# Quantised projection interleaved with attention, part of the softmax sums on VectorE, and Q of four heads moved between x blocks

**Profile.** How to read it: one execution, slowest core, us unless ns; L and a number is a source line. 1 busy time by engine, 2 the same in 40 slices (tenths; PEclk the granted TensorE clock), 3 DMA queues, 4 the chain that set the end, 5 groups by cost and what they waited for, 6 DMA issues and landing times.

```text
span 1786.2 us, 25897 instructions; the slowest of 8 cores (1781.8 to 1786.2 us)
## 1 busy us (share of the span) xinstructions
PE 1723.0 (96%) x9524; PEld 886.9 (50%) x9524; DVE 619.5 (35%) x864; ACT 494.0 (28%) x961; POOL 55.2 (3%) x105
## 2 busy tenths in 40 slices
PE   2789999999999999999999999999999999999999
PEld 2668655555555555544444444444444444444444
DVE  6865166544433444334531221221212212122120
ACT  3434355656666665565600000000000000000000
POOL 0000000000000000000000000000000000000000
PEclk8989999999999999999999999999999999999999
DMA  9994523322122122212235656556555565565640
GB/s 272 265 240 159 95 49 60 60 48 48 33 40 48 30 43 48 44 29 48 48 84 109 127 105 130 121 98 132 106 121 121 105 136 113 104 130 104 129 96 24
DMA packets 32952, 174.11 MB, mean 97 GB/s; under 512 B 3904, under 2 KB 8000, under 8 KB 16320
## 3 DMA queue, kind: packets, MB, share of 16 engines
q0 software_dynamic: 14256, 102.83, 35.1%
q1 hardware_dynamic: 18576, 69.62, 11.0%
HBM read 258.48 MB, written 16.78 MB: 154 GB/s over the span
## 4 chain that ended last, share of the span: by engine, by line
PE 93%; DMA 4%; DVE 1%; issue 0%; ACT 0%; DVEq 0%; SPq 0%; ACTq 0%
PE ps_o L706 25%; PE ps_o L715 25%; PE ps_q L647 22%; PE ps_av L679 6%; PE ps_sc L663 6%; PE ps_sum L679 5%; DMA xblk<-x 4%; PE ps_q L604 2%; PE psA_k L591 2%; PE psA_v L591 2%; PE psA_tr L573 1%; DVE lnst L356 1%; DVE xn_tm L375 0%; ACT vtmp L471 0%; ACT expb L536 0%
## 5 line engine op out<-in xcount | busy, mean ns | idle before, releaser
L647 PE MATMUL ps_q<-xnt,ring_s 128*128 128x512 bf16 x1792 | 498.4, 380 | 0.0
L536 ACT ACTIVATE expb<-ps_sc,bias_s 128x128 bf16<-128x128 f32 (+3 forms) x787 | 385.9, 502 | 271.3 <-PE ps_sc L663 266.1
L715 PE MATMUL ps_o<-qat,ring_s 128*128 128x512 bf16 x2048 | 447.2, 379 | 0.0
L706 PE MATMUL ps_o<-xnt,ring_s 128*128 128x512 bf16 x2048 | 447.2, 379 | 0.0
L706 PEld LDWEIGHTS ps_o<-xnt,ring_s 128*128 128x128 bf16 x2048 | 200.6, 98 | 241.2
L715 PEld LDWEIGHTS ps_o<-qat,ring_s 128*128 128x128 bf16 x2048 | 200.1, 98 | 241.9
L457 DVE TENSOR_TENSOR outst<-ps_o,xt_s 128x512 f32<-128x512 f32 x64 | 41.2, 686 | 706.4 <-PE ps_o L715 706.4
L400 DVE RECIPROCAL recb<-ps_sum 128x128 f32<-128x128 f32 x256 | 223.7, 920 | 42.4 <-PE ps_sum L679 42.0
L647 PEld LDWEIGHTS ps_q<-xnt,ring_s 128*128 128x128 bf16 x1792 | 168.0, 98 | 119.7 <-issue 0.3
L679 PE MATMUL ps_av<-expb,vt 128*128 128x512 bf16 (+3 forms) x756 | 212.4, 293 | 2.7 <-DVE expb L412 2.5
L663 PE MATMUL ps_sc<-qat,kt 128*128 128x128 bf16 (+3 forms) x700 | 212.1, 303 | 1.7 <-ACT vt L475 0.8
(11 more groups left out here) (41 smaller groups left out, 392.0 us busy)
## 6 DMA issues: line engine op xcount, KB each, us to landing
xblk<-x SPq DMA_DIRECT2D x32, 1024.0 KB, 15.9
ring_s<-wqi POOLq DMA_DIRECT2D x32, 1024.0 KB, 11.6
ring_s<-wo POOLq DMA_DIRECT2D x32, 1024.0 KB, 9.8
ring_s<-wq POOLq DMA_DIRECT2D x31, 1024.0 KB, 9.8
xt_s<-xt SPq DMA_DIRECT2D x32, 512.0 KB, 12.1
out<-outst SPq DMA_DIRECT2D x32, 512.0 KB, 11.6
wkv_s<-wkv POOLq DMA_DIRECT2D x1, 2048.0 KB, 21.3
scl<-scales SPq DMA_DIRECT2D x32, 64.0 KB, 11.3
```

What stands on the lines that cost most here:

```text
L536: ins = e.activation(expb[:, T % ESLOTS * 512 + a * 128:T % ESLOTS * 512 + b * 128], ps_sc[:, T % 2 * 512 + a * 128:T % 2 * 512 + b * 128] ...
L647: ins = e.matmul(ps_q[:, c * 512:(c + 1) * 512], panel(h)[:, dt * 128:(dt + 1) * 128], xnt[:, dt * 1024 + c * 512:dt * 1024 + (c + 1) * 51 ...
L706: ins = e.matmul(ps_o[:, p0 + c * 512:p0 + (c + 1) * 512], panel(nf)[:, dt * 128:(dt + 1) * 128], xnt[:, dt * 1024 + c * 512:dt * 1024 + ( ...
L715: ins = e.matmul(ps_o[:, p0 + c * 512:p0 + (c + 1) * 512], panel(no)[:, h * 128:(h + 1) * 128], qat[:, h * 1024 + c * 512:h * 1024 + (c + ...
```

**Old kernel.**

| | value |
|---|---|
| time, median of 3 runs | 1788.05 us (1787.73 to 1788.51) |
| time of the profiled execution, all cores | 1787.78 us |
| its span on the slowest core | 1786.2 us (cores 1781.8 to 1786.2) |
| TensorE busy | 1723.0 us, 96% |
| VectorE busy | 619.5 us, 35%; of it masks 55.9 us (x256), normalising 44.1 us (x64) |
| ScalarE busy | 494.0 us, 28%; exp 385.9 us |
| score matmuls | the first start between 210 and 215 us, the last end between 895 and 900 us |
| sum-pass matmuls | 756 recorded, 212.4 us |
| DMA | 154 GB/s of HBM reads over the span; engines 98% busy in the first 100 us |
| granted TensorE clock | 0.988 of full speed on the slowest core |

**Task.**

```python
def reference(L0_attn_hidden_states, L0_attn_Wq, L0_attn_Wkv, L0_attn_Wo, L0_ffn_w_q, L0_ffn_scales):
    x = L0_attn_hidden_states                       # (4, 2048, 4096) float32
    xn = _layernorm(x, axis=-1)
    x = x + _L0_attn_ref(xn, L0_attn_Wq, L0_attn_Wkv, L0_attn_Wo) + _L0_ffn_ref(xn, L0_ffn_w_q, L0_ffn_scales)
    return x
# _L0_attn_ref: 32 query heads of 128, one key/value head, causal, ALiBi bias, softmax, output projection Wo
        q = (hidden_states @ Wq).reshape(B, S, nh, hd)
        kv = hidden_states @ Wkv
        k, v = (kv[..., :hd], kv[..., hd:])
        scores = jnp.einsum('bqhd,bkd->bhqk', q, k) * scale
        scores = jnp.where(causal[None, None], scores + bias[None], -jnp.inf)
        probs = jax.nn.softmax(scores, axis=-1)
        attn = jnp.einsum('bhqk,bkd->bqhd', probs, v)
        out = attn.reshape(B, S, H) @ Wo
# _L0_ffn_ref: one projection with weights in blocks of 32 with a scale each
        q = w_q.astype(jnp.float32) - 128.0
        W = (q.reshape(O, I // BLOCK, BLOCK) * scales[:, :, None]).reshape(O, I)
        return jnp.einsum('bsi,oi->bso', A, W)
```

**Change tried.**

1. The 32 panels of the quantised projection are taken through TensorE between the attention tiles, together with Q of heads 4 to 31 (`FILL` is the order, `FILL_DONE` how many fill matmuls are done by each tile). VectorE adds x to each result, and it is kept in DRAM (`part`) until the last stage, which holds only the Wo matmuls and adds it back.
2. For units 32 to 62 (heads 16 to 31 without the last unit) the ones pass is left out. VectorE adds the probability tiles in float32, merges two accumulators, splits the result into two bf16 parts, and TensorE sums these with two matmuls for each unit.
3. `LAG` is 3 instead of 2. A panel is dequantised in four parts, and reciprocals and normalising are placed at fixed distances after a unit.
4. In stage one, the last parts of Q of heads 0 to 3 stand behind the transposes of x blocks 7 and 8, and the K/V weights are loaded one block later.

```diff
-LAG = 2
+LAG = 3
 SPAN_MAX = 54.0
 UNDERFLOW = 104.0
+VECTOR_SUMS = (32, 63)
...
+def fill_plan():
+
+
+
+    n_panels = NH - UPFRONT + 32
+    need, own = [], []
+    for t in TILES:
+        unit = UNITS[t["u"]]
+        blocks, length = t["hi"] - t["lo"], unit["last"] + 1 - unit["first"]
+        scalar = sum(0.26 + 0.107 * (b - a) for a, b, _ in t["segs"])
+        vector = (0.22 if t["diag"] is not None else 0.0) + 4.4 / length
+        if summed_by_vector(t["u"]):
+            vector += 0.06 + 0.135 * blocks + 1.8 / length
+        need.append(max(scalar, vector))
+        own.append((2 if summed_by_vector(t["u"]) else 3) * 0.054 * blocks)
...
+    order, n_q, n_f = [], 0, 0
+    for i in range(n_panels):
+        q_left = NH - UPFRONT - n_q
+        due = any(end(min(i + 1 + k, n_panels - 1)) > first_tile[UPFRONT + n_q + k] - 3 for k in range(q_left))
+        if n_f == 32 or (q_left and due):
+            order.append(("q", UPFRONT + n_q))
+            n_q += 1
+        else:
+            order.append(("f", n_f))
+            n_f += 1
...
+    part_d = nc.dram_tensor("part", [D, 1024], F32, kind="Internal").ap()
...
             2: [("q", 0, 1, 1), ("q", 1, 0, 1), ("q", 1, 1, 1)],
             3: [("q", 0, 2, 1), ("q", 1, 2, 1), ("q", 2, 0, 2)],
-            4: [("q", 0, 3, 1), ("q", 1, 3, 1), ("q", 2, 2, 2)],
-            5: [("kv", 4), ("kv", 0), ("vt", 4), ("kv", 1), ("vt", 0)],
-            6: [("kv", 5), ("vt", 1), ("kv", 2), ("vt", 5), ("q", 3, 0, 2), ("vt", 2)],
-            7: [("kv", 6), ("kv", 3), ("vt", 6), ("q", 3, 2, 2), ("vt", 3)],
-            8: [("kv", 7), ("vt", 7)],
+            5: [("kv", 0), ("kv", 4), ("vt", 0), ("kv", 1), ("vt", 4)],
+            6: [("kv", 5), ("vt", 1), ("kv", 2), ("vt", 5)],
+            7: [("kv", 6), ("vt", 2), ("kv", 3), ("vt", 6)],
+            8: [("kv", 7), ("vt", 3), ("vt", 7)],
+        }
+
+        between_blocks = {
+            7: [("q", 0, 3, 1), ("q", 1, 3, 1), ("q", 2, 2, 2)],
+            8: [("q", 3, 0, 2), ("q", 3, 2, 2)],
         }
 
...
+            if g == 3:
+                share += [(j, 0, job_matmuls(j)) for j in between_blocks.get(t, [])]
...
+        quarter_tile = {(ob, part): chunk_tile(2 * FILL.index(("f", ob))) - 8 + part
+                        for ob in range(32) for part in range(4)}
...
+            for n in range(64):
+                ob, c = n // 2, n % 2
+                e.wait_ge(sem["fev"], n + 1)
+                e.dma_start(out=part_d[ob * 128:(ob + 1) * 128, c * 512:(c + 1) * 512],
+                            in_=fst[:, c * 512:(c + 1) * 512]).then_inc(sem[f"fst{c}"], 16)
+                if ob + 1 < 32:
+                    e.dma_start(out=xtf[:, c * 512:(c + 1) * 512],
+                                in_=xt_d[(ob + 1) * 128:(ob + 2) * 128, c * 512:(c + 1) * 512]).then_inc(
+                                    sem[f"xt{c}"], 16)
+                if c == 1 and ob + 3 < 32:
+                    e.wait_ge(sem["deq"], 4 * (ob + 1))
+                    e.dma_start(out=scl[:, ob % 3 * 128:(ob % 3 + 1) * 128],
+                                in_=scales_d[ob + 3]).then_inc(sem[f"sc{ob % 3}"], 16)
+
+            for c in range(2):
+                e.wait_ge(sem[f"fst{c}"], 32 * 16)
...
-            e.wait_ge(sem["xld11"], 3 * 16)
+            e.wait_ge(sem["q0mm"], q0_count(0))
+            e.dma_start(out=panel(3), in_=panel_source(3)).then_inc(ring_landed(3)[0], 16)
+            e.wait_ge(sem["xld21"], 3 * 16)
             e.dma_start(out=wkv[:], in_=wkv_d).then_inc(sem["wkv"], 16)
             e.dma_start(out=masks[:], in_=masks_d).then_inc(sem["masks"], 16)
-            for n in range(3, 96):
-                if n < 5:
-                    e.wait_ge(sem["q0mm"], q0_count(n - 3))
+            e.wait_ge(sem["xld01"], 5 * 16)
...
+            def accumulate(t):
+                k, i = n_added[t["T"]], t["T"] - UNITS[t["u"]]["first"]
+                a0, s0, lo, hi = i % 2 * 512, t["T"] % ESLOTS * 512, t["lo"] * 128, t["hi"] * 128
+                e.wait_ge(sem["exp"], t["T"] + 1)
+                if t["diag"] is not None:
+                    e.wait_ge(sem["mask"], t["n_mask"])
+                if i < 2:
+                    if k >= 2:
+                        e.wait_ge(sem["merge"], n_summed[t["u"]])
+                        e.wait_ge(sem["low"], n_summed[t["u"]])
+                    e.tensor_copy(acc[:, a0:a0 + 512], expb[:, s0:s0 + 512]).then_inc(sem["acc"], 1)
+                else:
+                    e.wait_ge(sem["acc"], k - 1)
+                    e.tensor_tensor(acc[:, a0 + lo:a0 + hi], acc[:, a0 + lo:a0 + hi], expb[:, s0 + lo:s0 + hi],
+                                    ALU.add).then_inc(sem["acc"], 1)
+
+            def merge(u):
+                e.wait_ge(sem["acc"], n_added[UNITS[u]["last"]] + 1)
+                e.tensor_tensor(acc[:, 0:512], acc[:, 0:512], acc[:, 512:1024], ALU.add).then_inc(sem["merge"], 1)
+
+            def split(u):
+
+                e.wait_ge(sem["merge"], n_summed[u] + 1)
+                if n_summed[u] >= 1:
+                    e.wait_ge(sem["usum"], n_summed[u])
+                e.tensor_copy(acc_hl[:, 0:512], acc[:, 0:512]).then_inc(sem["high"], 1)
+                e.wait_ge(sem["high"], n_summed[u] + 1)
+                e.tensor_tensor(acc_hl[:, 512:1024], acc[:, 0:512], acc_hl[:, 0:512],
+                                ALU.subtract).then_inc(sem["low"], 1)
+
...
+            def dequant(ob, part):
+                n = PANELS.index(("f", ob))
+                if part == 0:
+                    e.wait_ge(*ring_landed(n))
+                    e.wait_ge(sem[f"sc{ob % 3}"], (ob // 3 + 1) * 16)
+                w = panel(n).rearrange("p (t c) -> p t c", c=128)[:, part * 8:(part + 1) * 8, :]
+                s = bass.AP(scl, ob % 3 * 128, [[3 * 128, 128], [0, 8], [1, 128]])
                 e.scalar_tensor_tensor(w, w, 128.0, s, ALU.subtract, ALU.mult).then_inc(sem["deq"], 1)
 
+            def fill_evac(n):
+
+                k, b = chunks_before("f", n), n % 2
+                e.wait_ge(sem["fill"], n + 1)
+                e.wait_ge(sem[f"xt{b}"], (k // 2 + 1) * 16)
+                if k >= 2:
+                    e.wait_ge(sem[f"fst{b}"], (k // 2) * 16)
+                e.tensor_tensor(fst[:, b * 512:(b + 1) * 512], ps_q[:, b * 512:(b + 1) * 512],
+                                xtf[:, b * 512:(b + 1) * 512], ALU.add).then_inc(sem["fev"], 1)
+
+            def finish_units(T):
+
+                for u in range(64):
+                    after = T - UNITS[u]["last"]
+                    if summed_by_vector(u):
+                        if after == 2:
+                            merge(u)
+                            split(u)
+                        elif after in (6, 7):
+                            reciprocal_part(u, 2 * (after - 6))
+                            reciprocal_part(u, 2 * (after - 6) + 1)
+                        elif after == 8:
+                            normalize(u)
+                    elif LAG < after <= LAG + 4:
+                        reciprocal_part(u, after - LAG - 1)
+                    elif after == LAG + 5:
+                        normalize(u)
+
...
+            for T in range(NTILES + LAG + 6):
+                if T < NTILES and TILES[T]["diag"] is not None:
+                    mask_tile(TILES[T])
+                finish_units(T)
+                if 1 <= T <= NTILES and summed_by_vector(TILES[T - 1]["u"]):
+                    accumulate(TILES[T - 1])
+                if T >= 1:
+                    for n in chunks_done(T - 1):
+                        if FILL[n // 2][0] == "f":
+                            fill_evac(n)
+                for ob, part in dequant_parts(T):
+                    dequant(ob, part)
 
...
+                    if summed_by_vector(TILES[T - ESLOTS]["u"]):
+                        e.wait_ge(sem["acc"], n_added[T - ESLOTS] + 1)
...
+                passes = [(ps_av, vt[:, t["kb"] * 128:(t["kb"] + 1) * 128])]
+                if not summed_by_vector(u):
+                    passes.append((ps_sum, ones[:]))
+                for ps, lhsT in passes:
                     for i, (lo, hi) in enumerate(t["runs"]):
                         ins = e.matmul(ps[:, b * 512 + lo * 128:b * 512 + hi * 128], lhsT,
                                        expb[:, T % ESLOTS * 512 + lo * 128:T % ESLOTS * 512 + hi * 128],
                                        start=(first and i == 0), stop=(last and i == len(t["runs"]) - 1))
                 ins.then_inc(sem["av"], 1)
 
+            def unit_sum(u):
+
+                b = u % 2
+                e.wait_ge(sem["low"], n_summed[u] + 1)
+                e.wait_ge(sem["norm"], u - 1)
+                for i in range(2):
+                    ins = e.matmul(ps_sum[:, b * 512:(b + 1) * 512], ones[:], acc_hl[:, i * 512:(i + 1) * 512],
+                                   start=(i == 0), stop=(i == 1))
+                ins.then_inc(sem["usum"], 1)
+
...
-                    q_matmuls(q_share(T))
```

(142 more changed lines are left out.)

39 lines of the change are left out of this document (12 added, 27 removed).

**After the run.** New time over old: 0.9704, so faster.

The kernel after takes 1734.78 us (median of 4 runs, 1734.34 to 1735.54) against 1787.89 us for the kernel before (4 runs, 1787.39 to 1788.51): 53.1 us less, ratio 0.9704, 95% interval 0.9692 to 0.9717. Its profiled execution has a span of 1732.8 us on the slowest core (cores 1727.5 to 1732.8).

A forecast was written before the change was run, and what follows sets the result against it. The prediction took TensorE, busy 96% of the span, to bound the kernel: 1788 - 46 (sum pass) - 5 (layernorm stage) + 6 (new waits) = 1743 us, range 1728 to 1768 us.

The forecast's parts named there:

- 1,100 blocks of 128 columns less 62 matmuls put back: Sum pass of units 32 to 62: 59 us of TensorE time removed, 13 us put back, net 46 us saved.
- the moved columns save nothing by themselves: Quantised projection moved from last stage into attention: the same columns paid earlier, 442 us, with no saving by itself.
- VectorE would stay under its limit in attention: Attention: VectorE has 825 us of work in a stage of 1,082 us, 76%, so TensorE stays the limit.
- The allowance for late masks: Attention: masks can queue on VectorE behind a merge, reciprocals or a quarter panel; 6 us of new waits allowed.
- The strongest way to the slower side: Heads 16 to 31: VectorE's order costs 63 us, dequantisation waits 40 us, about 1840 us; slower by over 0.2%: 9%.
- The 5 us in the layernorm stage: Layernorm stage: work moved ahead of about 100 us fills idle TensorE time there, 5 us gained.
- the cost of attention before: Attention stage: 686 us before the change, the base for 686 - 46 + 442 = 1,082 us after.

**Why the prediction was right.**

The kernel was forecast at 1743 us (1728 to 1768) and took 1734.8. The reason was right: TensorE bounds the kernel, moved matmuls cost the same wherever they stand, and most of the gain is the columns taken away. The forecast is 8 us too high because its smaller terms were off: 6 us too much for waits and 7.6 us of gain that it did not see, against 5 us expected in the layernorm stage that did not come. That the first and the last of these nearly cancel is luck.

**Main cause.** The sum pass of heads 16 to 31 (all but the last unit) left TensorE. I counted 1,100 blocks of 128 columns less 62 matmuls put back, 46 us. With all sums back on TensorE and the rest as changed (only the plan of the fill follows the sums), the kernel took 1779.4 us: the sums account for 44.6 of the 53.1 us.

**Moving the quantised projection is free, but it is what makes the sums pay.** I had forecast that the moved columns save nothing by themselves, and that VectorE would stay under its limit in attention (825 us of work, 76% busy; measured 704 us, 65%, and 72% between 650 and 1000 us, where it has the sums). Both held. What I left unsaid is that the second depends on the first. With the sums on VectorE and the projection left in the last stage, VectorE is busy 318.5 of 350 us in heads 16 to 31, TensorE waits for it, and attention ends at 898.3 us (897.8 in the kernel before). That kernel took 1823.9 us, with a long stretch at a lower clock behind attention; with its first quantised panel dequantised earlier it took 1792.3 us, 5.3 us more than the kernel before. The 442 us of projection stretch attention to 1,076 us and so give VectorE the room.

**The allowance for late masks was too large.** I put 6 us of new waits into the sum, for masks queued behind reciprocals, merges or quarter panels. Measured: 0.2 us of TensorE waits in the whole of attention. The strongest way to the slower side, in which VectorE sets the pace and 0.17 us is lost on each tile of heads 16 to 31, did not occur.

**The 5 us in the layernorm stage: wrong.** The step was that TensorE's idle time ahead of 100 us, once filled, shortens the stage. It was filled (busy 20.0 of 20 us from 80 to 100 us, 14.6 before), but the first score stands at 210.0 us in both. With the old layernorm stage put back the kernel took 1734.2 to 1735.6 us in its undisturbed executions, no difference. The work moved forward leaves TensorE alone with bare transposes after x block 8: it waits 2.4 us for normalised x at 131 us, and the mean granted clock from 120 to 140 us is 0.83 where it was 1.00. From 100 to 120 us it is the other way round, 1.00 where it was 0.80. The gap moved by 20 us, and the slow clock with it. Why the two cancel so exactly was not tested.

**Missed: 7.6 us at the end of attention.** The step that failed was the cost of attention before, which I took as dense. Its Q projection ends before the last head, and those tiles ran bare; in front of them a 4.4 us dequantisation of a whole panel held two masks, TensorE idled 2.3 us and then ran at 1.2 GHz for about 3 us. With interleaving alone the kernel gained these 7.6 us (1787.05 to 1779.4). With interleaving but no fill in the last head it kept about half (1783.0 to 1785.1 us in its four undisturbed executions). That the other half is the long dequantisation is argued from the trace, not shown by a run: the lag of three tiles in place of two, or the new places of the reciprocals, could have taken the same wait away.

Put together: 1787.9 - 44.6 (sums) - 7.6 (end of attention) + 0 (layernorm) + 0 (masks) = 1735.7 us against 1734.8 measured; the rest is the difference between the medians of the kernel before in two sets of runs, 1787.9 and 1787.05. The 44.6 and the 7.6 us are the two steps of one chain of kernels (before, interleaved, after), so that they add up is no further evidence.

**What to carry to other kernels.**

Work handed from the limiting engine to a second one pays only where the second has room in that stage, and the average over the span (35% busy here) doesn't tell; count its work against the stage's length after the relief. Here 91% busy was already too much, since the engines also wait for each other in turn, and 72% was not. Independent matmuls from another stage are good filler for exactly this: they cost the limiting engine nothing extra and lengthen the stage for all other engines. Keep some filler to the very last tile, and don't put a long instruction of the helping engine ahead of work that the limiting engine waits for: a 4.4 us dequantisation held TensorE for 2.3, 4.1 or 5.25 us depending on its place, and in quarters, in the kernel after, no wait above 0.2 us is seen.

**What the runs showed of the hardware.**

- A wait of 4.1 us of TensorE at the start of the last stage went with a granted clock of 0.81 for some 170 us behind it, on six of eight cores in three executions and on all eight in the fourth. With the wait gone from that place, all seven executions of that kernel, on another chip, had every core at a mean clock of 0.985 or more. The length of the wait alone doesn't decide it: that kernel has a wait of 5.25 us in the second to last unit of attention, some 20 us ahead of the last stage, with no stretch at 0.81 behind it. The price of the clock is seen within one execution: cores 0 and 3 both waited 4.1 us, and core 0, at 0.81, took 1821.5 - 1790.4 = 31.1 us longer than core 3, back at full clock by 910 us. Why six cores and not eight, and why this wait, stays open.
- The 0.81 state comes to pairs of neighbouring cores (0 and 1, 2 and 3, 4 and 5), and it can come where nothing near it was edited: in the kernel with interleaving, all sums on TensorE and no fill in the last head, cores 2 and 3 ran at it from about 150 to 300 us in the profiled execution, and in five more of ten executions one or two pairs have a similarly lower mean clock (0.973 to 0.979).
- Cutting a 4,096-column dequantisation into four raises it from 4.42 us to 4 x 1.21 = 4.86 us.
